# Gate edges put in order by sets of destination tiles, and four experts beside the gate's loop

**Profiler page.** How to read it: one execution, slowest core, us unless ns; L and a number is a source line. 1 busy time by engine, 2 the same in 40 slices (tenths; PEclk the granted TensorE clock), 3 DMA queues, 4 the chain that set the end, 5 groups by cost and what they waited for, 6 DMA issues and landing times. The chain is left out here.

```text
span 9900.8 us, 159813 instructions
## 1 busy us (share of the span) xinstructions
PE 7916.6 (80%) x45913; PEld 5535.0 (56%) x45913; DVE 6613.6 (67%) x11194; ACT 2384.1 (24%) x5038; POOL 3184.4 (32%) x2993
## 2 busy tenths in 40 slices
PE   3288659999999979578866788888888888777595
PEld 3144358888888856225643455555555555455364
DVE  5346657777778943797763788888888888632222
ACT  3034311111110012113431233333333333221121
POOL 0400025555555610000010555555555555300202
PEclk6699869999999989899988899999999999889797
DMA  1100011111111120000003555555555555500222
GB/s 51 34 3 0 0 31 27 27 27 27 27 27 29 24 41 30 33 0 1 0 11 128 161 166 167 168 165 166 167 166 166 168 168 166 127 10 26 88 83 77
DMA packets 517745, 738.61 MB, mean 75 GB/s; under 512 B 169973, under 2 KB 373735, under 8 KB 515739
## 3 DMA queue, kind: packets, MB, share of 16 engines
q0 software_dynamic: 177856, 476.11, 18.0%
q1 hardware_dynamic: 339803, 261.44, 9.0%
HBM read 656.66 MB, written 81.72 MB: 75 GB/s over the span
## 5 line engine op out<-in xcount | busy, mean ns | idle before, releaser
L2408 POOL DMA_INDIRECT kept_XT<-ktable,edge_coli x1248 | 1298.9, 1041 | 1054.1 <-PE edge_pacc L2532 711.3
L1287 PE MATMUL gate_sums<-gate_pick,gate_wide 128*120 128x350 bf16 x9216 | 1406.4, 312 | 115.7 <-DVE gate_wide L1223 115.7
L1111 POOL DMA_INDIRECT gate_gs<-gate_stable,gate_idx x1024 | 1160.8, 1134 | 958.9 <-DVE gate_idx L1175 668.2
L1287 PEld LDWEIGHTS gate_sums<-gate_pick,gate_wide 128*120 128x120 bf16 x9216 | 1215.0, 133 | 284.3 <-issue 131.0
L2499 PE MATMUL edge_pq<-kept_X,edge_MT 128*128 x3312 | 964.8, 424 | 62.9 <-issue 33.7
L2532 PE MATMUL edge_pacc<-kept_XT,edge_M 128*128 128x264 f32 x2448 | 921.4, 464 | 0.0
L2609 ACT ACTIVATE sums_acc<-edge_pacc x1632 | 638.5, 391 | 1132.5 <-PE edge_pacc L2532 1112.4
L2499 PEld LDWEIGHTS edge_pq<-kept_X,edge_MT 128*128 128x128 f32 x3312 | 510.8, 192 | 481.8 <-issue 473.6
L2531 PE MATMUL edge_pacc<-edge_zb 128*128 128x264 bf16 x1632 | 488.6, 299 | 191.9 <-DVE kept_XT L2728 181.8
L2408 POOL DMA_INDIRECT edge_rest<-ktable,edge_coli x416 | 444.2, 1068 | 310.7 <-PE edge_pacc L2532 195.5
L2531 PEld LDWEIGHTS edge_pacc<-edge_zb 128*128 128x128 bf16 x1632 | 161.6, 99 | 650.4 <-issue 646.3
(11 more groups left out here) (576 smaller groups left out, 13860.3 us busy)
## 6 DMA issues: line engine op xcount, KB each, us to landing
edge_attr<-in_edge_attr SPq DMA_DIRECT2D x1664, 32.0 KB
gate_row<-gate_rows SPq DMA_DIRECT2D x130, 256.0 KB
edge_mask<-step_mask SPq DMA_DIRECT2D x824, 28.2 KB
kept_XT<-ktable,edge_coli POOLq DMA_INDIRECT x1248
gate_gs<-gate_stable,gate_idx POOLq DMA_INDIRECT x1024
kept_XT<-in_L_ffn_w SPq DMA_DIRECT2D x16, 1024.0 KB, 9.4
early_experts<-gate_y SPq DMA_DIRECT2D x49, 256.0 KB, 2.2
moe_ey<-early_experts SPq DMA_DIRECT2D x14, 896.0 KB, 6.6
```

Of the source, the lines that this page charges most:

```text
L1111: nc.gpsimd.indirect_dma_start(gs[:, g[1] % 2, u, :], None, stable, bass.IndirectOffsetOnAxis(ap=idx[:, g[1] % 2, u:u + 1], axis=0)).then_ ...
L1287: last = nc.tensor.matmul(sums[0:RW, c, 0:RB], wide[:, g[1] % 2, r, u, :], pick[:, g[1] % 2, u, c * RB:(c + 1) * RB], start=False, stop=False)
L2408: nc.gpsimd.indirect_dma_start(kv(g, h)[:, n % HG, H1:], None, ktable, bass.IndirectOffsetOnAxis(ap=coli[:, g[1] % 2, n:n + 1], axis=0)).t ...
```

**Old kernel.**

| what | value |
| --- | --- |
| time, median of 3 runs (lowest to highest) | 9890.63 us (9890.49 to 9893.03) |
| the profiled execution's own time, and its span | 9902.5 us, 9900.8 us |
| granted TensorE clock, mean over the span | 0.917 |
| busy: TensorE matmul, VectorE, ScalarE, GpSimd | 7916.6, 6613.6, 2384.1, 3184.4 us |
| layer 0 in the profile: layernorm; first gather; mixer | 23 to 166; 166 to 417; 417 to 1240 us |
| second layernorm; gate's preparation; gate's loop | 1240 to 1285; 1285 to 1385; 1385 to 3542 us |
| end of the gate; experts 2 and 3 with the sum | 3542 to 3589; 3589 to 3966 us |
| one table load of ScalarE in the loop (mean of 49) | 1283 ns |

**Computes.**

```python
x = x + L0_gnn(layernorm(x), ...) + L0_mix(layernorm(x), ...)
# L0_ffn, on h = layernorm(x):
h16 = (h @ W_gat).reshape(M, 4, 4)                 # heads x experts
a_src, a_dst = (h16 * att_src).sum(-1), (h16 * att_dst).sum(-1)
e = leaky_relu(a_src[src] + a_dst[dst], 0.2)       # src, dst: edges and loops
ee = exp(e - e_max[dst])
denom = segment_sum(ee, dst)
agg = segment_sum(h16[src] * (ee / denom[dst])[:, :, None], dst) + b_gat
scores = layernorm(agg).reshape(M, 4, 4).mean(1)
w = softmax(top2(scores))
out = sum over e of g[e] * (gelu(h @ W1[e] + b1[e]) @ W2[e] + b2[e])
```

**Modification.** The edges are first put in order of nine "windows" (sets of 128 places out of 1152), so that each four steps touch one window only. A new phase ahead of the first layernorm computes every edge's place with running sums; GpSimd then writes the 1024 steps' edges (source, lane, row; 12 bytes each) to their places in DRAM with one indirect DMA per step. These writes are spread over the phases: 96 beside the first layernorm, 64 in the first gather, 64 and 512 in the mixer, 32 in the second layernorm, and the last 256 in the gate's preparation, which waits for all of them, reads the ordered edges back and turns them. In the loop the one-hot rows have 128 places instead of 1050, the select has one matmul of 24 columns per part instead of two of 100, and TensorE loads the four offsets of a group's windows into registers. There are 132 groups instead of 128. All four experts, their second biases included, are computed in the loop, two in each of the first 98 groups; `experts_phase` is replaced here by `combine_phase`, which fetches the four stored outputs and adds them with their gates. The first gather also reads `k.XT` in its matmuls directly and its loop is written out. Cut to its core:

```diff
-RL = 1050
 RH = 6
-TH = 25
+NW = 9
+RL = NW * P
+SG = 132
+SL = SG * U0 * P
+def send(nc, pool, places, n):
+    ...
+        for u in range(CHUNK):
+            ...
+            nc.gpsimd.indirect_dma_start(places.slots, bass.IndirectOffsetOnAxis(ap=places.chunk[:, c % 3, u, 3:4].bitcast(I32), axis=0),
+                                         places.chunk[:, c % 3, u, 0:3], None, bounds_check=SL - 1, oob_is_err=False).then_inc(places.sent[c % 3], 16)
+def places_phase(nc, k, a, places):
+                ...
+                for j in range(NW):
+                    nc.vector.tensor_scalar(member[:, j, 1:], w[:], float(j), None, ALU.is_equal).then_inc(members, 1)
+                ...
+                for j in range(NW):
+                    chain(nc.vector.tensor_tensor_scan(run[:, j % 2], one[:], member[:, j], 0.0, ALU.mult, ALU.add))
+                    chain(nc.vector.copy_predicated(place[:], member[:, j, 1:].bitcast(I32), run[:, j % 2, 1:]))
 def mixer_phase(...):
+                send(nc, pool, places, 64)
                 ...
+                send(nc, pool, places, 512)
 def gate_phase(...):
+                def _(pool):
+                    send(nc, pool, places, S0 - places.done)
                 ...
+                    all_sent(places, sp)
+                    sp.dma_start(sl[:].rearrange("q r c -> q (r c)"), places.slots.rearrange("(q r) c -> q (r c)", q=SP16)).then_inc(slots_in, 16)
                 ...
                     def body(g, tile):
                         logits.wait(act, g, 1)
                         nc.scalar.activation(msg[:, :, GW:MW], msg[:, :, GW:MW], ACT.Exp).then_inc(exps.sem, 1)
-                        if tile and g[1] == 0:
-                            y_done.wait(act, i)
+                        if tile:
+                            y_done.wait(act, after(g, -1), 1)
                             for e in range(2):
                                 ...
-                        if tile and g[1] == 1:
-                            y_done.wait(act, i, 1)
-                            y_stored.wait(act, i)
+                            y_done.wait(act, g, 1)
+                            y_stored.wait(act, after(g, -1), 16)
                             nc.scalar.activation(y[:], ey[:], ACT.Copy).then_inc(y_ready.sem, 1)
                 ...
                     def scatter(g):
+                        r = windows_of(g)
                         picked.wait(pe, g, 1)
                         widened.wait(pe, g, 1)
                         for u in range(U0):
-                            for r in range(3):
-                                for c in range(3):
-                                    last = nc.tensor.matmul(sums[0:RW, c, 0:RB], wide[:, g[1] % 2, r, u, :], pick[:, g[1] % 2, u, c * RB:(c + 1) * RB],
-                                                            start=False, stop=False)
+                            for r3 in range(3):
+                                last = nc.tensor.matmul(sums[0:RW, bass.ds(r[u // 4], P)], wide[:, g[1] % 2, r3, u, :], pick[:, g[1] % 2, u, :],
+                                                        start=False, stop=False, skip_group_check=True)
                 ...
                     def body(g, tile):
-                        if tile and g[1] == 0:
-                            hidden(g[0])
+                        if tile:
+                            hidden(g)
                         select(after(g, 1))
                         scatter(g)
-                        if tile and g[1] == 1:
-                            down(g[0])
+                        if tile:
+                            down(g)
+def combine_phase(nc, k, early, gates, dst):
+                ...
+                    for e in range(E0):
+                        for t in range(GT):
+                            x = dst[:, i * GT + t, :]
+                            last = nc.vector.scalar_tensor_tensor(x, y[:, i % 2, e, t, :], gates[:, i * GT + t, e:e + 1], x, ALU.mult, ALU.add)
```

More of the change, by code:

```diff
@@ L54 @@
 U0 = 8
-RL = 1050
 RH = 6
-TH = 25
-assert RL * RH >= N and 256 * TH >= N and 3 * 512 >= RL
+NW = 9
+RL = NW * P
+assert RL * RH >= NP
+BE = U0 // 2 * P
+SG = 132
+assert SG % 2 == 0 and SG * 2 >= (E0_EDGES + NW * (BE - 1)) // BE
+SL = SG * U0 * P
+CHUNK = 32
 E_EDGES = 200000
@@ L200, in _, with __init__ @@
                                               base=N - 1, pattern=[[-P, NT]], channel_multiplier=-1))
-def layernorm_phase(nc, k, name, src, keep=None, scale=None, shift=None, ball=None):
+class Places:
+    def __init__(self, nc, k, es):
+        s = Scope(nc, es, "places")
+        self.slots, self.moves, self.windows = k.dram("gate_slots", (SL, 3)), k.dram("gate_moves", (P, S0, 4)), k.dram("place_windows", (1, SG + 2, 4), I32)
+        self.chunk = s.sb("chunk", [P, 3, CHUNK, 4])
+        self.fetched = [s.pool_dma_sem(f"fetched{b}") for b in range(3)]
+        self.sent = [s.pool_dma_sem(f"sent{b}") for b in range(3)]
+        self.done = 0
@@ new lines, in send, with fetch @@
+def send(nc, pool, places, n):
+    chunks = S0 // CHUNK
+    def fetch(c):
+        nc.gpsimd.dma_start(places.chunk[:, c % 3], places.moves[:, c * CHUNK:(c + 1) * CHUNK, :]).then_inc(places.fetched[c % 3], 16)
+    first = places.done // CHUNK
+    if first == 0:
+        fetch(0)
+        fetch(1)
+    for c in range(first, first + n // CHUNK):
+        pool.wait_ge(places.fetched[c % 3], 16 * (c // 3 + 1))
+        for u in range(CHUNK):
+            if u == 8 and c + 2 < chunks:
+                if c > 0:
+                    pool.wait_ge(places.sent[(c - 1) % 3], 16 * CHUNK * ((c - 1) // 3 + 1))
+                fetch(c + 2)
+            nc.gpsimd.indirect_dma_start(places.slots, bass.IndirectOffsetOnAxis(ap=places.chunk[:, c % 3, u, 3:4].bitcast(I32), axis=0),
+                                         places.chunk[:, c % 3, u, 0:3], None, bounds_check=SL - 1, oob_is_err=False).then_inc(places.sent[c % 3], 16)
+    places.done += n
@@ new lines, in all_sent, with _ @@
+def all_sent(places, eng):
+    for b in range(3):
+        eng.wait_ge(places.sent[b], 16 * CHUNK * len(range(b, S0 // CHUNK, 3)))
+def places_phase(nc, k, a, places):
+    with ExitStack() as es:
+        s = Scope(nc, es, "pl")
+        si = s.sb("si", [P, S0], I32)
+        di = s.sb("di", [P, S0], I32)
+        ti = s.sb("ti", [P, 2, S0], I32)
+        w = s.sb("w", [P, S0])
+        hi = s.sb("hi", [P, S0])
+        member = s.sb("member", [P, NW, S0 + 1])
+        run = s.sb("run", [P, 2, S0 + 1])
+        one = s.sb("one", [P, S0 + 1])
+        place = s.sb("place", [P, S0])
+        moves = s.sb("moves", [P, S0, 4])
+        windows = s.sb("windows", [1, SG + 2, 4], I32)
+        junk = s.sb("junk", [P, S0])
+        empty = s.sb("empty", [P, SG, 3])
+        tri = s.sb("tri", [P, P])
+        tot = s.sb("tot", [P, NW])
+        z = s.sb("z", [P, 4, NW])
+        zi = s.sb("zi", [P, NW], I32)
+        bi = s.sb("bi", [P, 2 * SG + 4], I32)
+        bf = s.sb("bf", [P, 2 * SG + 4])
+        of = s.sb("of", [P, 2 * SG + 4])
+        off = s.sb("off", [1, SG + 2, 4])
+        pc = s.ps("pc", [P, 2, 512])
+        loaded, made, order, cleared, members, totals, counted, placed, kept = (s.sem(n) for n in (
+            "loaded", "made", "order", "cleared", "members", "totals", "counted", "placed", "kept"))
+        with nc.Block() as block:
+            @block.sync
+            def _(sp):
+                sp.dma_start(di[:], a["L0_ffn_edge_index"][1]).then_inc(loaded, 16)
+                sp.dma_start(si[:], a["L0_ffn_edge_index"][0]).then_inc(loaded, 16)
+                sp.wait_ge(made, 6)
+                for j in range(U0):
+                    sp.dma_start(places.slots[j * (SL // U0):(j + 1) * (SL // U0)].rearrange("(p r) c -> p (r c)", p=P),
+                                 empty[:].rearrange("p r c -> p (r c)")).then_inc(cleared, 16)
+                sp.wait_ge(placed, 1)
+                sp.dma_start(places.moves, moves[:]).then_inc(kept, 16)
+                sp.wait_ge(placed, 2)
+                sp.dma_start(places.windows, windows[:]).then_inc(kept, 16)
+                sp.wait_ge(cleared, 16 * U0)
+                sp.wait_ge(kept, 32)
+            @block.gpsimd
+            def _(pool):
+                nc.gpsimd.affine_select(out=tri[:], in_=k.ones[:], compare_op=ALU.is_ge, fill=0.0, base=-1,
+                                        pattern=[[1, P]], channel_multiplier=-1).then_inc(made, 1)
+                nc.gpsimd.iota(bi[:], pattern=[[1, 2 * SG + 4]], base=0, channel_multiplier=0).then_inc(made, 1)
+                nc.gpsimd.memset(one[:], 1.0).then_inc(made, 1)
+                nc.gpsimd.memset(place[:], 0.0).then_inc(made, 1)
+                nc.gpsimd.memset(empty[:, :, 0:2], 0.0).then_inc(made, 1)
+                nc.gpsimd.memset(empty[:, :, 2:3], float(RH)).then_inc(made, 1)
+            @block.scalar
+            def _(act):
+                for j in range(NW):
+                    act.wait_ge(members, j + 1)
```

(164 more changed lines are left out.)

211 lines of the change are left out of this document (92 added, 119 removed).

**After the run.** The kernel now needs 1.8% more time.

| what | before | after |
| --- | --- | --- |
| time, median of 4 runs (lowest to highest) | 9891.83 us (9890.49 to 9899.5) | 10075.66 us (10066.18 to 10082.65) |
| ratio, 95% interval | | 1.0184 (1.0169 to 1.0198) |
| span of the profiled execution | 9900.8 us | 10064.5 us |
| granted TensorE clock over the span | 0.917 | 0.842 |
| busy: TensorE matmul, VectorE, ScalarE, GpSimd | 7916.6, 6613.6, 2384.1, 3184.4 us | 7138.2, 6087.8, 2590.8, 4248.0 us |

The change made the kernel 184 us (1.8%) slower, where 300 us of gain were forecast. All times compared here are of executions in the faster of two states; only the last experiment had slower ones, two of its four. Laid side by side, the stages of the two traces tell where. "Forecast" is the step of the prediction for that stage.

What follows compares the result with a forecast made beforehand. ScalarE's queue was to bound the 98 groups with experts, GpSimd's gathers the other 34. Gains of 420 (loop) and 270 (experts' phase) less 95, 30 and 265 gave 300 us: 9590 us, range 9460 to 9760.

Steps and rivals of the forecast that it cites:

- The ring: 98 groups with experts: ScalarE's queue closes a chain from exponential to next exponential in every group, about 13.7 us each.
- 13.7 us: Length of one group with experts, from chain, scatter, expert and bias matmuls, and table load.
- so 1340 us: 98 groups with experts: total at about 13.7 us a group, against 1745 us before.
- its two parts of the loop: Gate's loop: 1340 us for 98 groups with experts, 385 us for the other 34, written as about 1735.
- The places phase: Ahead of everything: computing the edges' places adds about 95 us.
- the preparation with its 256 writes: Gate's preparation: last 256 writes alone 330 us, reading back and turning about 35, against 100 before: a loss of 265.
- the writes beside the mixer: Mixer: 512 indirect writes at about 1.28 us take about 660 us beside its 668, at most some 30 us longer.
- the sum alone: Experts' phase: falls from 377 us to about 105 us, 196 VectorE operations of 0.48 us, a gain of 270.
- the groups without experts: Other 34 groups of the loop: held by GpSimd's eight gathers, 11.3 us each, so 385 us.
- The three costs together: Losses of 95 us for the places phase, 30 for the mixer's writes and 265 for the gate's preparation.
- The way to a loss that was named: Twelve-byte writes landing at 2 us each: mixer 360 us longer, other phases 180, preparation 190 more, 10,300 us; slower 0.10.

Runs made afterwards that it cites:

- the last experiment: Against the changed kernel, only experts 0 and 1 in the loop, experts 2 and 3 in their own phase: 9701.58 and 9706.4 us, two others 9872.69 and 9877.34.

**Why the prediction was wrong.**

The main cause of the measured outcome: with experts in every group, the chain exponential, messages, scatter, expert matmuls, copy, table load, next exponential runs through ScalarE's in-order queue once per group, TensorE waits about 3.4 us in each turn, and its granted clock over the 98 groups fell from 0.99 to 0.74. These groups took 1833 us where 1340 were forecast. With only TensorE's wait filled by matmuls of zeros, the clock was 0.99 and they took 1419 us; with only the copy moved behind the next exponential, the clock was 0.98 and they took 1136 us, and the whole kernel 9383 us, 5.2% less than the kernel before.

- **The ring was foreseen, its clock was not.** The prediction named every link of the chain and put a group at 13.7 us (its terms add up to 13.5, and its two parts of the loop to 1725 us where it wrote 1735; these slips are small beside what follows). With the wait filled by matmuls of zeros, so at the high clock, a group measured 14.25 us. The step that failed is the one from 13.7 us a group to "so 1340 us" for the 98 groups: it took the durations of expert matmuls from a loop in which TensorE was busy 95% of the time at a clock of 0.99, and used them in a loop that makes TensorE wait; it put the clock's fall at nothing and gave no reason. There a group took 18.7 us on average (1833 / 98); the four matmuls that end one expert took 3.5 to 3.8 us in about seven of ten cases, not 1.99. Of the 493 us that the 98 groups took beyond the forecast, 414 are the clock, by the run with zeros in the wait; the rest is some 55 us for the ring's 0.55 us more per group at the high clock and some 22 for the loop's start.
- **The same trace held the warning.** In two stages of the kernel before in which TensorE waited much, the clock was low: 0.59 in the second layernorm and 0.52 in the gate's preparation, by the two rows below (length, then busy us of TensorE first, clock third from the end), against 0.93 in the mixer's second pass and 0.99 in the loop. The Trainium skill, page "TensorE: Matmul & The Clock Gate", section "HAM oscillation — how this bites in real kernels", describes a kernel whose waits in each tile let the clock fall again and again. The trace of the kernel after agrees, with the clock at 0.74 and an expert's second matmuls at 379 ns in some groups and about 634 ns in most, though what TensorE waits for here is VectorE and not a transfer.

```profile
1240.00:1297.00 57.00, 20.18 (x98) 17.94 (x98) 38.10 (x156) 17.26 (x23) 0.00 (x0) 0.59 0.08 29
1285.00:1385.00 100.00, 44.01 (x199) 42.91 (x199) 23.32 (x43) 13.52 (x9) 0.00 (x0) 0.52 0.16 24
```

- **The terms that held.** The places phase cost 75 us (95 forecast), the preparation with its 256 writes 255 us more (265), the writes beside the mixer 54 us (at most 30), the sum alone saved 276 us (272), the groups without experts saved 28 us (27). The three costs together, 384 us against 390, came out nearer than each of them, because their misses cancel: that is luck. The writes beside the mixer were the one cost above its forecast: GpSimd's instructions took 1.07 us on average there (523.94 us for 489) and 0.97 in the preparation (252.67 for 261).
- **The way to a loss that was named did not happen.** The prediction's one way to a slower kernel was twelve-byte writes landing far slower than GpSimd issues them, at 2 us each. They took GpSimd 1.03 us and 0.30 of issue each; a write landed 2.1 us after its issue (median), and GpSimd went on meanwhile. The kernel became slower by another way, which had no chance of its own in the prediction.
- **What the rest of the change is worth.** With the copy moved behind the next exponential, the 98 groups took 1136 us against 1745 before; this and the 276 us of the expert phase outweigh the 384 us for places, writes and preparation, and the kernel gained 509 us (9891.83 - 9383.11).

**What to carry to other kernels.**

Before a stage's matmuls are cut, ask what TensorE will do in the time that comes free: if it will wait for other engines in every turn, cost what remains at the lower clock too, and take both sums into the range. Where an in-order queue serves two chains, as ScalarE did for the messages and the experts, put the work that the longer chain waits for first, and what only frees a buffer behind it; here moving one copy behind the next exponential was worth 693 us.

**What the runs showed of the hardware.**

- Adding work made a loop faster: 1176 matmuls of zeros (512 columns each, 2.78 us per group) took 415 us off the kernel, as the granted clock went from 0.74 to 0.99.
- The low level showed with TensorE busy 81% of the stage. Behind a wait of 3.2 to 3.5 us in each group, the scatter took 1.9 to 2.8 us in nearly all groups (1.54 at the high level), and the expert matmuls after it ran low in most (634 ns in the median against 379); the hidden layer's matmuls, which follow those without a wait, were high again (275 ns in the median).
- A longer wait did not mean a lower clock: with only two experts beside the loop TensorE waited 7.4 us ahead of every second scatter, yet the clock was 0.85 and the expert matmuls took 379 ns in the median. Why the level fell and rose where it did is not shown.
- One of the eight gathers of a group took GpSimd about 1.83 us instead of 0.95, the one that ran beside the later part of VectorE's wide rows, in nearly every group of the timelines looked at. That VectorE is the cause was not tested.
